# Two of the four relative-value groups of a unit issued between the first turned scores and the first value products

### What is the reference?

```python
x: (2, 2048, 256); H, dk = 16, 16; MAX_LEN = 256
xn = layernorm(x)
Q, K, V = per-head projections of xn
rel_pos = arange(L)[None, :] - arange(L)[:, None] + (MAX_LEN - 1)
scores = einsum('bhld,bhrd->bhlr', Q, K) / 4 + einsum('bhld,lrd->bhlr', Q, relative_k[rel_pos])
attn = softmax(scores)
out = einsum('bhlr,bhrd->bhld', attn, V) + einsum('bhlr,lrd->bhld', attn, relative_v[rel_pos])
x = x + (out @ Wo.T + bo) + mixture_of_experts(xn)      # top 2 of 8 experts
```

### What was edited?

For j of 1 to 7 of a half, quarters 0 and 1 of the relative values are issued after the relative-key products of the step and ahead of the values of pair 0; quarters 2 and 3 stay at the end. For j = 0 all four stay at the end. The matmuls, their operands and the work of the other engines are the same. The fourth low part is on VectorE before and after.

```diff
                 h, j = half_at(k, LAG_RV)
                 rel_on = h >= 0 and exists(it, h * HALF_C)
+                first = 2 if rel_on and j else 0
                 for pair in range(2):
                     if turning:
                         turned_scores(it, k - LAG_X, pair)
@@
                     if pair == 0 and exists(it, k):
                         rel_products(it, k)
+                    if pair == 0 and first:
+                        for quarter in range(first):
+                            rel_values(it, h, j, quarter)
                     if pair and exists(it, k - LAG_A):
                         max_rows(it, k - LAG_A)
                     if summing:
                         values(it, k - LAG_PV, 2 * pair)
                         values(it, k - LAG_PV, 2 * pair + 1)
                 if rel_on:
-                    for quarter in range(4):
+                    for quarter in range(first, 4):
                         rel_values(it, h, j, quarter)
```

### What does the profiler show before the change?

The page is one execution under the profiler, slowest core; times in us unless marked ns, Lnnn a source line. Parts: engine busy times, 40 slices in busy tenths (PEclk is TensorE's granted clock), DMA queues, the critical chain, the costliest instruction groups (busy, mean ns, idle before and its releaser), DMA issues. The chain is left out here.

```text
span 3586.8 us, 166713 instructions
## 1 busy us (share of the span) xinstructions
PE 3292.6 (92%) x65430; PEld 2603.2 (73%) x65430; DVE 2736.0 (76%) x7853; ACT 2629.0 (73%) x5852; POOL 2195.9 (61%) x2407
## 2 busy tenths in 40 slices
PE   7599999999999999999999999999999996999990
PEld 4367777777777777777777777777777775579980
DVE  6488888888888888888888888888888886534443
ACT  3288888888888888888888888888888884334440
POOL 0167777777777777777777777777777764810006
PEclk9779999999999999999999999999999998579995
DMA  6766666666666666666666666666666664722124
GB/s 211 231 215 212 211 211 214 215 210 208 212 212 214 213 214 212 210 211 211 212 210 209 212 211 210 212 212 215 212 209 211 215 208 142 270 71 65 61 63 143
DMA packets 356377, 701.33 MB, mean 196 GB/s; under 512 B 59545, under 2 KB 168706, under 8 KB 355346
## 3 DMA queue, kind: packets, MB, share of 16 engines
q1 hardware_dynamic: 349458, 673.92, 58.1%
q0 software_dynamic: 6144, 16.79, 1.4%
HBM read 343.02 MB, written 347.46 MB: 193 GB/s over the span
## 5 line engine op out<-in xcount | busy, mean ns | idle before, releaser
L851 POOL TENSOR_TENSOR pt_near<-pt_full,pt_near 128x512 f16<-128x512 f32 (+3 forms) x1984 | 1839.4, 956 | 780.2 <-DVE pt_near L1156 779.5
L1063 ACT ACTIVATE pt_full<-pb,exp_bias 128x512 f32<-128x512 f32 x2048 | 1316.1, 694 | 437.3 <-PE pb L946 395.0
L1136 DVE TENSOR_REDUCE part_max<-pb 128x1 f32<-128x512 f32 (+3 forms) x1376 | 770.0, 573 | 155.4 <-PE pb L904 153.7
L999 PE MATMUL pb<-pt_near,table_high 128*128 128x64 f16 (+6 forms) x18432 | 833.7, 187 | 0.9 <-DVE rel_out L1189 0.8
L1132 DVE CUSTOM_DVE_ANT_0 near_sum<-pb,skewed 128x512 bf16<-128x512 f32 (+3 forms) x1216 | 675.2, 571 | 200.6 <-PE pb L904 175.4
L999 PE MATMUL pb<-pt_near,table_low 128*128 128x64 f16 (+6 forms) x9216 | 818.2, 187 | 0.0
L999 PEld LDWEIGHTS pb<-pt_near,table_high 128*128 128x128 f16 x18432 | 790.5, 97 | 1.1 <-DVE rel_out L1189 0.9
L999 PEld LDWEIGHTS pb<-pt_near,table_low 128*128 128x128 f16 x9216 | 772.7, 97 | 0.0
L938 PE MATMUL pb<-ident,skewed 128*128 128x128 f32 x3840 | 648.4, 287 | 48.9 <-ACT pt_full L1063 39.1
L972 PEld LDWEIGHTS pb<-v_head,pt_near 128*128 128x128 f16 x13440 | 432.2, 96 | 188.0 <-POOL pt_near L851 97.4
L972 PE MATMUL pb<-v_head,pt_near 128*128 128x33 f16 x13440 | 514.7, 178 | 13.9 <-POOL pt_near L851 7.0
(11 more groups left out here) (183 smaller groups left out, 4102.0 us busy)
## 6 DMA issues: line engine op xcount, KB each, us to landing
skewed<-rel_scratch SPq DMA_DIRECT2D x256, 576.0 KB, 5.5
rel_scratch<-rel SPq DMA_DIRECT2D x416, 319.5 KB, 3.4
rel_scratch<-rel SPq DMA_DIRECT2D x320, 320.0 KB, 2.8
skewed<-rel_scratch SPq DMA_DIRECT2D x64, 512.0 KB, 4.7
skewed<-rel_scratch SPq DMA_DIRECT2D x64, 448.0 KB, 4.3
k_stack<-planes_scratch SPq DMA_DIRECT2D x192, 96.0 KB, 4.9
planes_scratch<-planes SPq DMA_DIRECT2D x64, 256.0 KB, 2.3
rel_scratch<-rel SPq DMA_DIRECT2D x64, 256.0 KB, 2.7
```

The lines of the kernel that those rows point to most:

```text
L851: ins = nc.gpsimd.tensor_tensor(pt_piece(c, 1, a, z, near), pt_full[e][:, (a - 4 * g) * P:(z - 4 * g) * P], pt_piece(c, 0, a, z, near), AL ...
L999: ins = nc.tensor.matmul(acc[:, c0:c1, :], keep[table][:, w:w + P], pt_near[half][:, part, c0:c1, d - M_LO, a * SHIFTS:(a + 1) * SHIFTS], ...
L1063: nc.scalar.activation(pt_full[e][:, :], x_ps[e % 2][:, :], ACT.Exp, bias=exp_bias[:, 0:1]).then_inc(s_exp, 1)
L1136: ins = nc.vector.tensor_reduce(best, src, axis=AX.X, op=ALU.max)
```

### What were the times without the change?

| what | value |
|---|---|
| time, median of 3 | 3597.58 us (3597.44 to 3604.18) |
| the profiled execution's own time | 3588.57 us |
| its span | 3586.8 us, granted clock 0.945 |
| relative-key products, first to last | 169.4 to 2972.8 us, for 512 units |
| busy over the span | PE 92%, PEld 73%, DVE 76%, ACT 73%, POOL 61% |
| busy between 700 and 3000 us | PE 2210.50 of 2300 us, PEld 1760.97, DVE 1932.32, ACT 1940.75, POOL 1649.09 |
| granted clock between 700 and 3000 us | 0.99 |

### What was predicted before the run?

TensorE was taken to bound attention, not quite full because it waits for ScalarE's exponentials. A gain of 0.15 us over 448 units makes 67 us, for a forecast of 3530 us, range 3465 to 3610.

### Faster or slower?

The edit saved 3.2% of the run time.

The changed kernel takes 3485.66 us (3482.1 to 3486.96) against 3597.78 us before; the ratio is 0.9683, with a 95% interval of 0.9666 to 0.9699. It is 112 us faster; 67 us was forecast.

A forecast was written before the change was run, and what follows sets the result against it.

The forecast's parts named there:

- The forecast's way to the slow side: In attention, pair 1 comes 0.1 us later than the slack allows: 448 units add 45 us, 3642 us; slower 0.16.
- two units: Attention units with waits of 0.38 and 0.16 us for ScalarE's exponentials; worked-out gains 0.33 and 0.11 us, mean 0.22 us.
- The cut by a third: Mean gain per attention unit taken as 0.15 instead of 0.22 us, for hand-overs using slack and VectorE's masking having less time.
- The unit with a wait of 0.38 us: Attention unit claimed to gain the smaller of 0.38 and 0.63 - 0.30, 0.33 us.
- The one with 0.16 us: Attention unit claimed to gain the smaller of 0.16 and 0.63 - 0.52, 0.11 us.
- VectorE's masking: Masking the first half of relative values, once in eight units, has less time before TensorE needs its bank; no separate size.

### Why was the prediction right in direction and too small?

**What set the time.** It said that TensorE bounds attention and loses 0.33 us a unit waiting for ScalarE to take the exponentials of the first pair of turned scores (two of a unit's four groups of keys) out of the two PSUM banks, and that two of the four quarters of relative values put into that stretch would fill the wait. That held, and it is the main cause: the wait went from 137 us in 2300 us to 18.3 us in 2200 us, and the kernel from 3597.78 to 3485.66 us. With the two quarters moved behind the values of the first pair, still ahead of the second turned scores, it took 3493.26 us; moved just past the second turned scores, raw scores and maxima, it took 3603.93 us, with the wait back at 127.6 us of 2200 us. So it is the filled wait, not the split, and not the gap ahead of the values, which was back at 165.6 us in the run of 3493.26 us. The 0.33 us a unit was read too high: it holds gaps of some 0.17 us that stay with the quarters early, and all gaps ahead of the turned scores together fell from 0.55 to 0.35 us a unit, by 0.20 us.

The kernel guards these scores by bank. The Trainium skill, PSUM — Partial Sum Buffer, section "PSUM bank collisions raise a hardware error", says that TensorE writing a bank while ScalarE reads it raises an error, so that software has to guard by bank. No run here shows that.

**What it gives back.** It said that the second pair would come later, and with it ScalarE's copy of query rows, for which the next step waits, and that this slack of 0.63 us caps the gain. That held too. With two quarters early the copy ends 0.05 us before the next turned scores begin; with three early the next step waits for it by 158.4 us of 2200 us and the kernel takes 3609.9 us, slower than before; with one early that wait is gone and the kernel takes 3477.2 us, less than with two. The forecast's way to the slow side was thus real, but one more quarter away.

Its rule, that a step gains the smaller of its wait and of what the later second pair leaves of 0.63 us, can be tried on the means by place in the traces (a place is a step's number modulo 16, a head being sixteen steps). At places 0 to 4 the waits before are 0.27, 0.38, 0.44, 0.58 and 0.58 us; the slack is 0.63 us at each; one, two and three quarters take 0.40, 0.71 and 1.12 us there.

```
place                      0      1      2      3      4
one early, by the rule   0.27   0.38   0.40   0.40   0.40
one early, measured      0.30   0.42   0.41   0.41   0.42
two early, by the rule   0.19   0.30   0.36   0.50   0.50
two early, measured      0.15   0.30   0.40   0.51   0.52
three, by the rule      -0.22  -0.11  -0.05   0.09   0.09
three, measured         -0.23  -0.12  -0.02   0.10   0.10
```

So where this wait sets the step, the rule holds within 0.04 us, and no further loss at hand-overs shows.

**The step that failed is the size.** The forecast took 0.22 us as the mean gain of a unit, cut it to 0.15 us for hand-overs, and laid it on all 448 changed units: 67 us. Two things are wrong in it.

- The gain is not an even mean, and two units can't stand for all. In the traces, the steps at places 0 to 4, 6 and 7 gain 0.15 to 0.52 us each (without the clock); the other seven changed ones together come out at nothing. Early quarters in the first seven alone gave 3490.9 us, in the others alone 3577.84 us. Of those others, places 10, 11, 12 and 14 had nothing to fill (the gaps ahead of the turned scores are 0.34 us a step before and after), 15 had a wait of 0.16 us, 8 and 9 of 0.21 and 0.11 us. And at places 9 to 12 VectorE is busy 93 to 98% of the time before and 96 to 99% after, so that TensorE waits for it next: with the second seven alone early, place 8 gained 0.22 us, but with all early the filled wait only became another. The rows show that in the weight loads of the changed kernel, at the end of a step of place 8: raw scores, and then relative-key products that wait for VectorE's search.

```profile
1902.35 0.16 PEld L904 LDWEIGHTS pb<-k_stack,q_stack 48*128 48x128 f16 x3
1902.75 0.10 PEld L887 LDWEIGHTS pb<-rk_stack,q_stack 48*128 48x128 f16 x2 [0.25 <-DVE part_max L1140]
```

- The cut by a third was a guess without a row, and too strong. The unit with a wait of 0.38 us was one of place 1; steps there gain 0.30 us, where 0.33 us had been worked out (two quarters took 0.71 us, not 0.68 us). The one with 0.16 us was of place 15; steps there gain 0.05 us, where 0.11 us had been worked out. What was left out is the larger waits at places 2 to 4, 6 and 7. Places 0 to 4 give 60 us over 32 heads, places 6 and 7 some 32 us beside the clock.

**What was not in the sum.** TensorE's clock, 18.5 us of the difference between the two traces. Before, it was granted at half in 17 steps of one place, the one behind the first picks of relative values of a head (eight small float32 products), each 0.8 to 1.2 us longer for it; after, it stayed at full in attention. The parts are 60 + 32 + 18.5 us less 2 us lost at the nine other places, 109 us, against the 107.1 us by which the relative-key products span less. The medians lie further apart (112 us) than the two profiled executions (102 us); 24 other executions of the kernel before had a granted clock of 0.940 to 0.946 over the span, 0.942 in the middle, where the profiled one had 0.945, so the clock's part may be larger in the medians.

VectorE's masking, which the forecast named as a cost, shows as 29.0 us of idle weight loads in 2200 us. It lies at two places of a head: 0.36 us at place 1, where the gain is still what the rule gives, and 0.76 us at place 9, which VectorE sets anyway. Its own price can't be told from these runs.

What stays open: the five steps from place 8 to 12 take 27.2 us a head in the changed kernel where it was 27.0 us, 6 us over 32 heads, and no run isolates why. That place 11 alone is 0.38 us longer says less than it seems: before, it took 6.2 us in 20 of the 32 heads and 5.2 us in most others, with longer steps at places 9 and 12 in their stead and the same 27.0 us in all; after, nearly every head has the first form.

### What carries over to other kernels?

Where an engine with a fixed order of work waits for a buffer between two of its own products, the wait can be filled with independent work from the end of the step, but the filler delays all that hangs on the second product; so fill up to the wait, not past it (one quarter of 0.40 us gave 3477.2 us, two 3485.66 us, three 3609.9 us). Read the wait by stage, step by step over the period of the pattern, and ask in each which engine would wait next: a mean laid on all steps told the direction here, but gave 67 us where 112 us were to be had. Move the work to either side of the disputed point to test the cause; one position kept the gain and the next lost it.

### What did the runs show of the hardware?

The granted clock fell to half (0.51 in the window shown for it, the level of 1.2 GHz) for 3.4 us at a time within a stage in which TensorE is busy over 90% of the time; in the 5.10 us ahead of one such fall, TensorE was busy 4.97 us. From 250 us to the last relative-key products, every fall in the traces began 0.3 to 2.4 us after TensorE had picked the relative values by eight float32 products of 16 columns (16 matmuls in the trace, 1.94 us together in the timeline of before). But most of these picks bring none: a head has them twice, at places 5 and 13, and behind the second set the clock fell only once, in the kernel before.

In the one profiled execution of each, it fell 18 times in this stretch in the kernel before, 23 times with the quarters behind the maxima, 5 times with them behind the values, 12 times with them early in the seven places that leave this step as it was, and not at all in the four kernels that have one, two or three quarters ahead of the values in this step. The other executions agree: the granted clock over the whole span was 0.939 to 0.946 in those of the first two kernels and 0.950 to 0.955 in those of the last four. So the order of the work in this step bears on it, and the filled wait alone doesn't keep the clock up, as the 5 times show; what exactly does was not isolated.

The Trainium skill, TensorE: Matmul & The Clock Gate, section "What's actually happening", says that a gate passes half or all of the clock pulses by how busy TensorE has been. The two levels agree with the rows here (0.51 and 1.00); what the gate takes for busy, no run here shows.
